# Another order of turns, scores and late finishes in the chunk loop of a state-space and MLP layer

### What is the reference?

```python
def mixer(hs):                                    # x is (2, 2048, 256)
    z, xb, Bp, Cp, dt = split(hs @ W_in)          # 8 heads of 64
    state = state * exp(dt * A) + dt * x_t * B_t  # one step per token
    y = state . C_t + D * xh
    yg = y * silu(z)
    yn = yg * rsqrt(mean(yg * yg) + eps) * norm_w # gated rows
    return yn @ W_out
def first(x):
    hs = layernorm(x) * ln_w + ln_b
    return mixer(hs) + gelu(hs @ fc1_w + fc1_b) @ fc2_w + fc2_b + x
def second(x):
    comb = top2(softmax(x @ gate_w.T))            # router
    y = sum over experts (silu(x @ w1) * (x @ w2)) @ w3 * comb
    return y + (silu(x @ sw1.T) * (x @ sw2.T)) @ sw3.T
x = x + layernorm(first(layernorm(x)))
x = x + layernorm(second(layernorm(x)))
```

### Which lines change?

In the chunk loop the scores of the next chunk, and their masks, come ahead of the turn yT and of low_y. In chunk 3 the M product comes before yT, the two x_to_v turns stand inside the fc2 loop (ahead of k = 2 and k = 5), and out_proj comes after fc2 as in the other chunks. GpSimd works chunk 2's finish after the scale of chunk 3's gated rows, and VectorE takes the next block's first xbd ahead of finish_b. In block 7 the router's block 0 is turned in two halves at the places of x_to_v, and block 1 is turned (into banks W[1] and I) ahead of yT(7, 3); normed(1), the split of wsh and low(0) stand ahead of the finishes on VectorE. Near the end one silu_sh and two gate_sh stand one group earlier.

```diff
--- before.py
+++ after.py
@@ -281,7 +281,13 @@
         Y, I, O = bank("Y"), bank("I"), bank("O")
         OB = [W[0], O]
         YO = [O, Y]
-        TT = [[X[1], X[0]], [W[1], W[0]]]
+
+        def turned_at(n, k):
+
+            if n == 1:
+                return (W[1], I)[k]
+            return ((X[1], X[0]), (W[1], W[0]))[n % 2][k]
+
         GB = [Y, W[2]]
         H1 = [W[0], W[2]]
         H2 = [W[1], X[0], X[1]]
@@ -512,18 +518,22 @@
                                    hsT[:, k, :], start=(k == 0), stop=(k == KD - 1))
                 mm.then_inc(ct_done, 1)
 
+            def turn_half(n, k):
+
+                for c in range(CH):
+                    mm = pe.transpose(turned_at(n, k)[:, c * P:(c + 1) * P], vv[n % 2][:, c, k * P:(k + 1) * P], ident)
+                mm.then_inc(tr_done, 1)
+
             def turn_block(n):
                 pe.wait_ge(vf_ready, 4 * n + 4)
-                if n == 0:
-                    pe.wait_ge(s_ready, NB * 8)
                 if n == 1:
+                    pe.wait_ge(t1_done, NB * CH)
+                if n == 3:
                     pe.wait_ge(o_used, NB * CH - 1)
                 if n >= 2:
                     pe.wait_ge(flo_ready, 2 * (n - 1))
                 for k in range(KD):
-                    for c in range(CH):
-                        mm = pe.transpose(TT[n % 2][k][:, c * P:(c + 1) * P], vv[n % 2][:, c, k * P:(k + 1) * P], ident)
-                    mm.then_inc(tr_done, 1)
+                    turn_half(n, k)
 
             def in_three(bk, q, cols):
 
@@ -635,8 +645,6 @@
                                        xbd[:, c, XB + g * HD:XB + (g + 1) * HD],
                                        xw[:, c % 2, g * JH * HD:(g + 1) * JH * HD], start=True, stop=True)
                     mm.then_inc(inc_done, 1)
-                    if c == CH - 1:
-                        yT(i, c - 1)
                     pe.wait_ge(m_ready, i * 8 + 2 * c + 2)
                     if c > 0:
                         pe.wait_ge(t2_done, i * 4 + c)
@@ -647,19 +655,11 @@
                         mm = pe.matmul(Y[:, lo * HD:(lo + n) * HD], M[:, c % 2, h, :],
                                        xdt[:, c % 2, lo * HD:(lo + n) * HD], start=True, stop=True)
                     mm.then_inc(y_done, 1)
-                    if c == CH - 1 and i < NB - 1:
-                        pe.wait_ge(v_ready, i * 4 + 8)
-                        pe.wait_ge(s_ready, i * 8 + 8)
-                        x_to_v(0, X[1])
-                        out_proj(i, c - 1)
-                        x_to_v(1, X[0])
-                    elif c == CH - 1:
-                        out_proj(i, c - 1)
-                    else:
-                        if c > 0:
-                            yT(i, c - 1)
+                    if c < CH - 1:
                         scores(i, c + 1, 0)
                         scores(i, c + 1, 1)
+                    if c > 0:
+                        yT(i, c - 1)
                     if i == 0 and c == 0:
                         pe.wait_ge(w2_hi, 2)
                         pe.wait_ge(w2_lo, KF)
@@ -671,10 +671,26 @@
                         pe.wait_ge(o_used, i * 4 + c - 1)
                     for k in range(KF):
                         t = slice(c * P, (c + 1) * P)
+                        if c == CH - 1 and i < NB - 1 and k == 2:
+                            pe.wait_ge(v_ready, i * 4 + 8)
+                            pe.wait_ge(s_ready, i * 8 + 8)
+                            x_to_v(0, X[1])
+                        if c == CH - 1 and i == NB - 1 and k == 2:
+                            pe.wait_ge(vf_ready, 4)
+                            pe.wait_ge(s_ready, NB * 8)
+                            turn_half(0, 0)
+                        if c == CH - 1 and i == NB - 1 and k == 5:
+                            pe.wait_ge(ynt_ready, i * 4 + c)
+                            pe.wait_ge(ynl_ready, i * 4 + c)
+                            turn_half(0, 1)
+                        if c == CH - 1 and i < NB - 1 and k == 5:
+                            pe.wait_ge(ynt_ready, i * 4 + c)
+                            pe.wait_ge(ynl_ready, i * 4 + c)
+                            x_to_v(1, X[0])
                         pe.matmul(OB[c % 2][:, 0:DM], g_hi[:, k, t], fc2_r[:, 0, k, :], start=(k == 0), stop=False)
                         pe.matmul(OB[c % 2][:, 0:DM], g_hi[:, k, t], fc2_r[:, 1, k, :], start=False, stop=False)
                         pe.matmul(OB[c % 2][:, 0:DM], g_lo[:, k, t], fc2_r[:, 0, k, :], start=False, stop=False)
-                    if 0 < c < CH - 1:
+                    if c > 0:
                         out_proj(i, c - 1)
 
                 if i < NB - 1:
@@ -682,7 +698,7 @@
                     xbd_of(i + 1, 0)
                     xbd_of(i + 1, 1)
                 else:
-                    turn_block(0)
+                    turn_block(1)
                 yT(i, 3)
                 if i < NB - 1:
                     pe.wait_ge(o_used, i * 4 + 3)
@@ -695,7 +711,6 @@
                     mm = pe.transpose(I[:, at_:at_ + NE], lgT[n % 2][:, c * P:(c + 1) * P], ident[SL:SL + NE, SL:SL + NE])
                 mm.then_inc(lg_done, 1)
 
-            turn_block(1)
             third_part(0)
             out_proj(NB - 1, CH - 1)
             for n in range(1, NB):
@@ -996,7 +1011,7 @@
             def low(n):
                 for k in range(KD):
                     dve.wait_ge(fhi_ready, 2 * n + k + 1)
-                    dve.tensor_tensor(fr[RO[n]][:, 1, k, :], TT[n % 2][k][:, :], fr[RO[n]][:, 0, k, :].bitcast(F32),
+                    dve.tensor_tensor(fr[RO[n]][:, 1, k, :], turned_at(n, k)[:, :], fr[RO[n]][:, 0, k, :].bitcast(F32),
                                       ALU.subtract).then_inc(flo_ready, 1)
 
             for i in range(NB):
@@ -1106,37 +1121,36 @@
                         dve.tensor_tensor(S[q, :, g * HD:(g + 1) * HD], S[q, :, g * HD:(g + 1) * HD],
                                           X[1][q, 0:JH * HD].rearrange("p (j d) -> p j d", j=JH),
                                           ALU.add).then_inc(s_ready, 1)
-                    if c == CH - 1:
-                        low_y(i, c - 1)
                     dve.wait_ge(y_done, i * 4 + c + 1)
                     dve.wait_ge(t1_done, i * 4 + c + 1)
                     if c > 0:
                         dve.wait_ge(yg_ready, i * 4 + c)
                     dve.tensor_tensor(t2[:], t1[:], Y[:, :], ALU.add).then_inc(t2_done, 1)
-                    if 0 < c < CH - 1:
-                        low_y(i, c - 1)
                     if c < CH - 1:
                         mask(c + 1, 0)
                         mask(c + 1, 1)
+                    if c > 0:
+                        low_y(i, c - 1)
                     if i == 0 and c == 0:
                         for k in range(DI // P):
                             dve.wait_ge(w2_hi, 3 + k)
                             dve.scalar_tensor_tensor(wout_r[:, 1, k, :], wout_w[:, k, :], nrw[:, k:k + 1],
                                                      wout_r[:, 0, k, :].bitcast(F32), ALU.mult, ALU.subtract).then_inc(w2_lo, 1)
+                    if c == CH - 1 and i == NB - 1:
+                        normed(1)
+                        dve.wait_ge(wsh_hi, 1)
+                        dve.tensor_tensor(wsh[:, 1], w12_sh[:], wsh[:, 0].bitcast(F32), ALU.subtract).then_inc(wsh_lo, 1)
+                        low(0)
                     if c >= 2:
                         finish_b(i, c - 2)
                     if c > 0:
                         finish_a(i, c - 1)
                     elif i == NB - 1:
                         normed(0)
-                if i == NB - 1:
-                    dve.wait_ge(wsh_hi, 1)
-                    dve.tensor_tensor(wsh[:, 1], w12_sh[:], wsh[:, 0].bitcast(F32), ALU.subtract).then_inc(wsh_lo, 1)
-                    normed(1)
-                    low(0)
-                finish_b(i, CH - 2)
                 if i < NB - 1:
                     take_xbd(i + 1, 0)
+                    finish_b(i, CH - 2)
+                if i < NB - 1:
                     take_xbd(i + 1, 1)
                     dve.wait_ge(hst_ready, i * 2 + 4)
                     split_made(hsT[:], hs_made, i + WEIGHT_SPLITS + 1)
@@ -1146,6 +1160,7 @@
             dve.sem_inc(y_used, 2)
 
             low_y(NB - 1, CH - 1)
+            finish_b(NB - 1, CH - 2)
             normed(2)
             low(1)
             finish_a(NB - 1, CH - 1)
@@ -1375,9 +1390,9 @@
             last_adds(3)
             mix(10)
             mix(11)
-            last_adds(4)
             gate_sh(7, 1)
             gate_sh(7, 2)
+            last_adds(4)
             mix(12)
             mix(13)
             last_adds(5)
@@ -1423,7 +1438,7 @@
 
                 for k in range(KD):
                     act.wait_ge(tr_done, 2 * n + k + 1)
-                    act.activation(fr[RO[n]][:, 0, k, :], TT[n % 2][k][:, :], ACT.Copy).then_inc(fhi_ready, 1)
```

(7 more changed lines are left out.)

### What does the profiler show before the change?

How to read it: one execution, slowest core, us unless ns; L and a number is a source line. 1 busy time by engine, 2 the same in 40 slices (tenths; PEclk the granted TensorE clock), 3 DMA queues, 4 the chain that set the end, 5 groups by cost and what they waited for, 6 DMA issues and landing times.

```text
span 919.8 us, 14563 instructions
## 1 busy us (share of the span) xinstructions
PE 859.1 (93%) x4912; PEld 676.9 (74%) x4921; DVE 626.3 (68%) x1363; ACT 418.1 (45%) x837; POOL 544.2 (59%) x695
## 2 busy tenths in 40 slices
PE   3899999999999999999999999799889999999993
PEld 2668778778878878877877877678667777777772
DVE  5997877876876886886886886978712322333686
ACT  2753653653653553553553562662233333333355
POOL 2388298288288298298298268400157777776343
PEclk9999999999999999999999999999999999999997
DMA  8000100100100100100000032250533332223684
GB/s 265 1 1 1 47 1 1 46 1 1 47 1 1 47 1 1 47 1 1 1 1 1 1 103 84 77 147 24 177 103 103 102 102 102 101 102 97 237 267 154
DMA packets 40714, 59.74 MB, mean 65 GB/s; under 512 B 4631, under 2 KB 31095, under 8 KB 40399
## 3 DMA queue, kind: packets, MB, share of 16 engines
q1 hardware_dynamic: 31003, 36.18, 12.3%
q0 software_dynamic: 6816, 18.62, 6.1%
q10 hardware_dynamic: 2836, 4.18, 1.4%
HBM read 36.55 MB, written 22.41 MB: 64 GB/s over the span
## 4 chain that ended last, share of the span: by engine, by line
PE 48%; POOL 17%; DVE 14%; ACT 6%; issue 6%; DMA 2%; SPq 0%; POOLq 0%; DVEq 0%; ACTq 0%
PE W L785 9%; PE W L496 4%; PE W L498 4%; PE W L497 4%; POOL yg L1737 3%; POOL dx L1733 3%; PE O L825 3%; PE Y L825 3%; PE X L489 3%; DVE g_lo L1090 2%; ACT ygn L1492 2%; PE I L758 2%; POOL xdt L1696 2%; POOL S L1723 2%; POOL dx L1726 2%
## 5 line engine op out<-in xcount | busy, mean ns | idle before, releaser
L1753 POOL DMA_INDIRECT xl<-normed_x,gidx x71 | 69.8, 983 | 88.1 <-DVE gidx L1276 66.8
L785 PE MATMUL W<-w_s,he_sh 128*128 x284 | 96.0, 460 | 1.7 <-ACT he_sh L1574 1.7
L1068 DVE TENSOR_TENSOR_SCAN mid<-X,ident 128x512 f32<-128x512 f32 x64 | 77.6, 1220 | 19.2 <-PE X L614 17.6
L1492 ACT ACTIVATE ygn<-yg 128x512 f32<-128x512 f32 x32 | 20.2, 631 | 148.8 <-POOL yg L1737 148.8
L1767 POOL DMA_INDIRECT routed_y<-ob,sidx x71 | 70.1, 987 | 29.9 <-issue 18.0
L1293 DVE TENSOR_TENSOR he_sh<-he_sh,W 128x176 f32<-128x176 f32 x71 | 24.0, 338 | 86.7 <-ACT he_sh L1565 78.4
L496 PE MATMUL W<-split_h,split_w 128*128 128x512 f32 x176 | 80.4, 457 | 0.9 <-DVE partsT L1060 0.3
L1565 ACT ACTIVATE he_sh<-W 128x176 f32<-128x176 f32 x71 | 22.5, 317 | 112.4 <-PE W L785 112.4
L498 PE MATMUL W<-split_h,split_w 128*128 128x512 f32 x176 | 69.5, 395 | 0.0
L785 PEld LDWEIGHTS W<-w_s,he_sh 128*128 128x128 f32 x284 | 53.6, 190 | 21.2 <-issue 2.4
L497 PE MATMUL W<-split_h,split_w 128*128 128x512 f32 x176 | 68.8, 391 | 0.0
(11 more groups left out here) (318 smaller groups left out, 2640.2 us busy)
## 6 DMA issues: line engine op xcount, KB each, us to landing
yl<-routed_y SPq DMA_DIRECT2D x32, 256.0 KB, 3.8
xa<-x SPq DMA_DIRECT2D x8, 512.0 KB, 3.9
w_s<-w SPq DMA_DIRECT2D x1, 2816.0 KB, 11.2
mixed_x<-xa SPq DMA_DIRECT2D x5, 512.0 KB, 2.9
xa_rest<-mixed_x SPq DMA_DIRECT2D x5, 512.0 KB, 5.9
out<-xa_rest SPq DMA_DIRECT2D x20, 128.0 KB, 3.3
normed_x<-v SPq DMA_DIRECT2D x4, 512.0 KB, 3.1
normed_x<-hs_sh SPq DMA_DIRECT2D x4, 512.0 KB, 2.8
```

The source lines that it names most:

```text
L785: mm = pe.matmul(bk[:, 0:w], xT[:, k, :], w12_s[:, k, cols], start=(k == 0), stop=(k == KD - 1))
L1068: dve.tensor_tensor_scan(L[:, h, :], X[(h + 1) % 2][:, :], ident4[:, :, :].rearrange("p c t -> p (c t)"), 0.0, ALU.mult, ALU.add).then_inc ...
L1753: pool.indirect_dma_start(xl[:, n % XL, :], None, xn_dram, column(gidx, n)).then_inc(s_g[n % XL], 16)
```

### What were the times without the change?

| what | value |
|---|---|
| median of 3 runs | 923.47 us (921.18 to 924.83) |
| profiled execution, its own time | 921.65 us |
| its span | 919.8 us |
| mean granted clock of TensorE | 0.99 |
| TensorE busy | 859.1 us (93%) |
| VectorE busy | 626.3 us (68%) |
| GpSimd busy | 544.2 us (59%) |
| ScalarE busy | 418.1 us (45%) |

### Did it help?

Run time stayed within half a per cent, down by 0.36%.

In interleaved runs the kernel before took 923.08 us (median of 20, 919.82 to 925.78) and the changed one 919.76 us (median of 20, 917.98 to 921.44). The ratio is 0.9964, 95% interval 0.9954 to 0.9975: 3.3 us faster, by the interval 2.3 to 4.2 us. The changed kernel's profiled execution took 919.64 us with a span of 917.8 us; the clock granted to TensorE was 0.986 on average, 0.99 before.

What follows compares the result with a forecast made beforehand. TensorE looked like the limit in the chunk steps, VectorE at the block borders. Borders 2.1, last block -0.4 and end +0.7 gave about 2.5 us faster: 921.0 us, range 916.5 to 924.5.

Steps and rivals of the forecast that it cites:

- TensorE's waits for the scaled gated rows would vanish: In the 32 chunk steps TensorE's idle time, 12.1 us in 16 places, vanishes: about 1.5 us a block.
- VectorE at the border would return most of it: Between two blocks VectorE is the limit, so most of TensorE's gain is lost; net 0.2 to 0.45 us a block.
- the seven borders give about 2 us: At the block borders, each block comes 0.2 to 0.45 us earlier; seven borders give about 2 us.
- the last block loses some 0.4 us: In the last block VectorE's chain stays packed and loses some 0.4 us; first turn must precede the second normed block.
- the moved silu and gates give 0.7 us at the end: At the end silu fills ScalarE's 1.29 us wait, gates leave the late squares' way; GpSimd's scales leave about 0.7 us.

### Why was the prediction right in the time and not in every term?

The main cause: the change took the turn of the gated rows off the front of TensorE's order, and that removed 12.1 us of TensorE's waits, 1.5 us in each of eight blocks. Only 0.41 us a block reaches the end. The period of a block, from one start of VectorE's partsT copy to the next, fell from 69.82 to 69.41 us. Half of the loss was shown by itself: the same change moves the output product of chunk 2 behind all of fc2 and so starts VectorE's packed work at the block's border later. With nothing but that product moved ahead of the last third of fc2, the period fell further to 68.86 us and the kernel took 914.67 us, against 919.76 with the change as it stands. The other 0.6 us a block was not given back by any run. With the product moved, TensorE still waits about as long at the border, 0.4 us for the next block's split rows and mostly another 0.16 us for the partsT copy.

- The forecast that TensorE's waits for the scaled gated rows would vanish: right. No wait of that turn on PSUM bank X is left, and TensorE comes to the next block's projections 1.57 us earlier, counted from VectorE's first add of Y in the block. It takes both parts of the order. With only the turns of chunks 1 and 2 put back ahead of the next scores the period was 69.89 us; with only these two moved in the kernel before it was 69.78 at full clock. In the kernel before, the turn in chunk 3 waits for ScalarE's scaled rows and these for GpSimd's scale: with the earlier wait gone it starts at 295.08 us instead of 295.18 in the same block, and waits 1.78 us instead of 1.03. So TensorE's gain ahead of it is waited away there.
- The forecast that VectorE at the border would return most of it: right. Counted in the same way, finish_a of chunk 2 ends 0.66 us later (0.6 forecast), the split of the next block's rows starts 0.14 us later (0.2), and VectorE's two short waits behind it, 0.36 us for the output product and 0.29 us for the C projection, shrink to none and 0.16 us. The net is 0.41 us in each of the five equal periods (forecast 0.2 to 0.45). That the copy of xbd in the wait for GpSimd's scale matters was shown as well: with that copy alone put back behind finish_b the period was 69.71 us.
- The forecast that the seven borders give about 2 us: too small. The last partsT copy comes 3.28 us earlier. The five equal periods give 2.06 us of it, near the upper end of what was forecast, and the last one 0.39. The first border gave 0.83 us, counted from the start of the run: its period fell by 1.30 us (72.45 to 71.15), but the first partsT copy came 0.47 us later. The forecast took all borders for the one that its rows showed; what makes the first one different was not isolated.
- The forecast that the last block loses some 0.4 us: the way was right, the size too small. From the last partsT copy to the start of the routed stage it is 131.9 us before and 132.6 after. With only the copy of xbd put back, which leaves the last block as the change made it, it is 132.5 with no low clock in that block, so 0.6 us are the order's; which wait makes them was not isolated. In the changed kernel's profile the granted clock also fell to 0.50 between 581.5 and 584.9 us, behind a wait of 1.90 us.
- The forecast that the moved silu and gates give 0.7 us at the end: this term failed. The squares that waited 2.73 us wait 1.32, and the next norms are held by GpSimd's scales, as forecast. But the sixth group of norms starts 6.83 us after the fifth, 6.91 us in the kernel before: 0.1 us. In this profile the fifth group, with the silu now ahead of it, also starts 6.55 us after the fourth instead of 6.29, so both gaps together are 13.38 us against 13.20; in two other kernels with the same end (the turns of chunks 1 and 2 put back, and the copy of xbd put back) they are 13.09. So the end gave 0.1 us at most. GpSimd's eight small scale operations, taken as unchanged, now span 3.66 us from the first start to the last (897.26 to 900.92) where they spanned 2.83 us (898.81 to 901.64). The first of them before, and the first two after:

```profile
898.81 0.19 POOL L1778 TENSOR_SCALAR r<-sm 128x4 f32<-128x4 f32 x1 [2.99 <-ACT yl L1607]
```

```profile
897.26 0.73 POOL L1793 TENSOR_SCALAR r<-sm 128x4 f32<-128x4 f32 x1 [2.99 <-ACT yl L1623]
897.96 0.19 POOL L1794 TENSOR_SCALAR r<-sq 128x4 f32<-128x4 f32 x1
```

In the timeline VectorE works on the mixes (L1343, L1357) at that very time, which the removed gates had kept behind. That the two share something and so slow GpSimd was not isolated here. Some rows bear on it: VectorE's residual add of a chunk takes 0.42 us while GpSimd is idle and 1.47 us while GpSimd forms the gated rows; in the changed kernel's timelines of VectorE and then of GpSimd:

```profile
366.54 1.47 DVE L1001 TENSOR_TENSOR xa<-xa,o 128x256 f32<-128x256 f32 x1
...
371.51 0.42 DVE L1001 TENSOR_TENSOR xa<-xa,o 128x256 f32<-128x256 f32 x1
```

```profile
366.43 1.29 POOL L1753 TENSOR_TENSOR yg<-dx,sz 128x512 f32<-128x512 f32 x1
```

The Trainium skill, page "SBUF — State Buffer", section "Terms", says that VectorE and GpSimd arbitrate for one pair of SBUF ports, which is held for a whole instruction while the loser is blocked; by that, the slow add and the slow scale would have one cause, and these rows fit it. Not every VectorE operation is slowed so: in the kernel before, finish_a's sum of a PSUM bank and an SBUF tile took its usual 0.42 us at 370.36 while GpSimd formed gated rows from 369.66 to 371.02.

So the total (2.5 us forecast, 3.3 measured, 919.76 us against 921.0) came out near in part by luck: the main loop gave 1.2 us more than forecast, the last block and the end together 0.8 us less. These terms add up to 2.8 us. The profiled execution gained 2.0 us: from the start of the routed stage to the first final norms, where the order of work is the same, it lost 0.7 us, with the granted clock at 0.50 for 6.8 us instead of 3.4. Why the medians gained 3.3 us was not traced further.

### What carries over to other kernels?

When an order of work removes a wait of one engine, follow the first thing that the neighbouring engine takes from it: here the engine saved 1.5 us a block, and the place of a single product decided whether 0.4 or 1.0 us of that arrived. Where an engine waits in two places for the same chain of another engine, moving one of the two waits only lengthens the other; here one of two moved alone was worth nothing. Compare periods of a repeated event between traces: the five equal periods of the changed kernel's trace agree within 0.06 us, where its whole runs scatter by 3.5 us.

### What did the runs show of the hardware?

In the kernel before with nothing but the scores moved ahead of the turn in chunks 1 and 2, TensorE waits once in each block, 1.75 to 1.84 us, ahead of the turn in chunk 3. After four of these eight waits the granted clock stayed at 1.00; after the other four it was 0.50 for over 3 us. After the wait that ended at 295.08 us the 16 products of M took 1.90 us, after the one at 364.86 us 3.22 us, with a granted clock of 0.50 to 0.51 between 365 and 368 us. A wait of 1.9 us in the last block went both ways too: behind it the clock fell in the changed kernel, and it stayed at 1.00 with only the copy of xbd put back. The granted clock was 1.00 or 0.50 in these stretches, with values between only where a stretch holds the change. The Trainium skill, page "TensorE: Matmul & The Clock Gate", section "What's actually happening", lists these two states, 1.2 and 2.4 GHz, and the trace agrees. A block in which the clock fell was 1.6 us longer (71.4 against 69.8 us), so a wait merged from two shorter ones can cost more than their sum. The kernel that did only that was 0.4% slower than the kernel before; how much of this the clock makes over all its runs was not isolated.
